# A mixer without outputs for its first sample: gate sums from a folded matrix

## The chip, the cores and the metric

The kernel runs on the 8 cores of one Trainium2 chip. Every core works on the same program with its own data and none waits for another. The metric is the device time of the slowest core, in microseconds (us).

## What is computed

Four layers run on `x` of shape (4, 192, 56, 56). Each core finishes half of one sample. The second layer's channel gate takes one set of numbers, `xg[0]`, from the *first* sample, whichever sample the core works on. So every core carries two samples (sample 0 and its own) through the first layer. What matters here:

```python
# layer 0, end (att: attention output, C=192, hidden 768)
x1 = x + proj_w @ att + proj_b
y  = x1 + c2_w @ gelu(c1_w @ x1 + c1_b) + c2_b
# layer 1: gate numbers of the first sample only
g  = wg1 @ y                                  # 32 rows
g  = relu((g - bn2_m) * bn2_g / sqrt(bn2_v + eps) + bn2_b).mean(axis=(2, 3))
xg = relu(tanh(g @ wg2.T + bg2)) + beta
s  = xg[0]                                    # sample 0 sets the filter
xp = y.reshape(n, c, 7, h // 7, 7, w // 7).mean(axis=(3, 5))   # own sample
```

Layers 2 and 3 then use `y` of the core's own sample.

## The kernel before, in words

The program is a row of stages; the one that changes is `mixer`, which computes `y` above, followed by `channel_gate`. The two samples' 384 channels lie as three tiles of 128 partitions: tile 0 is channels 0 to 127 of sample 0, tile 1 is channels 128 to 191 of sample 0 (lower 64 rows) and channels 0 to 63 of the own sample (upper 64 rows), tile 2 is the rest of the own sample. The image is cut into 7 pieces of 8 rows, 448 columns; a piece is a step.

Each engine has its own program, written in order, and semaphores join them. TensorE runs `project(s)` (attention projection), `expand(s)` (192 to 768 channels, both samples, six groups of 128), `mix(s)` (768 back to 192), and `gate(s)` (`wg1` times the finished output), in the order project 0, then for each step expand s, project s+1, gate s-1, mix s. ScalarE takes GELU of the hidden values into `hid` (`c_hid`), and ReLU of the gate with a running scale. VectorE adds bias and residual, writes `out` (`c_out`), pools it, sums the gate, and *cuts* values: `cut` splits an fp32 tile into a rounded part and the rest, so that `product` (L94) gets a near-fp32 result from three one-pass products. Other matmuls (`pe.matmul` on fp32 tiles directly) run as two passes each, so the trace shows two records for one of them.

`mix(s)` fills three PSUM banks of 448 columns: tile 0 with 18 split products, tile 2 with 18, and tile 1, the shared one, with plain products, L1449 for its lower 64 rows (sample 0) and L1450 for its upper 64 (own sample), in turns. Four banks `po` go round among projection and contraction, four banks `ph` among expansion and gate; `taken`, `gelu_done` and `gate_relu` say when one is free. Elsewhere one place matters: `channel_gate` ends with seven one-column products (L1668) that place its result in rows 0 to 95 and 96 to 127, then 0 to 63 and 64 to 127, then 0 to 31, 32 to 63 and 64 to 127; an output's rows are the columns of the array that make it. SP's queue loads inputs and weights, GpSimd's queue stores `out` of the own sample to `x1` and the pooled sums to `xp`.

Of the kernel before, what the change touches and what calls it, by code (L numbers as in the profile page):

```python
# [1226 lines left out]
def mixer(nc, x, att, proj_wT, c1_wT, c2_wT, vec, x1, xp, kept, later):  # L1227
# [3 lines left out]
    with ExitStack() as ctx:  # L1231
# [16 lines left out]
        hid_hi, hid_lo = sb("c_hidh", [128, 6, 2, CH]), sb("c_hidl", [128, 6, 2, CH])  # L1248
        w1 = hid[:, :, :, :].rearrange("p a b n -> p (a b n)")[:, 0:3 * F].rearrange("p (t o) -> p t o", t=3)
        out = [sb(f"c_out{i}", [128, 3, 8, PW]) for i in range(2)]  # L1250
        act = sb("c_act", [NF, CH])
        pool_sum = sb("c_pool", [128, 3, 7, 7])
# [9 lines left out]
        gate_loaded = sem("c_gate_loaded")  # L1262
        kept_loaded = sem("c_kept_loaded")
# [22 lines left out]
        gate_product = sem("c_gate_product")  # L1286
# [21 lines left out]
        slot = {key: 3 * i for i, key in enumerate(turn)}  # L1308
        place = {"project": (0, 1, 2), "mix": (0, 2, 1)}
        tenants = [("gelu", k + 1) for k in range(12)]  # L1310
        for s in range(1, NS2):
            tenants += [("gelu", 12 * s + k + 1) for k in range(12)] + [("relu", s)]
        tenants.append(("relu", NS2))
        hidden_at = lambda k: tenants.index(("gelu", k + 1))
        gate_at = lambda s: tenants.index(("relu", s + 1))

        @block.sync
        def _(sp):
            def load(s):
                o = s % 2  # L1320
                if s >= 2:
                    sp.wait_ge(taken, slot["project", s - 2] + 3)
                sl = slice(s * CH, (s + 1) * CH)
                sp.dma_start(ain[o][:, :, :], av[0, :, :, sl]).then_inc(in_loaded[o], 16)
                sp.dma_start(xin[o][:, :, :], xv[0, :, :, sl]).then_inc(in_loaded[o], 16)

            def keep():
                ident, vectors, gating, gate_w, qkv_wT, tempr, qkv_rows, fc1_wT, fc2_wT, in_wT, dts_wT, bc_wT = later
                tiles = lambda w: w.rearrange("(t p) o -> p t o", p=128)
                sp.dma_start(kept["idf"][:, :], ident).then_inc(kept_loaded, 16)  # L1330
                sp.dma_start(kept["vec"][:, :], vectors).then_inc(kept_loaded, 16)
                sp.dma_start(kept["q_w"][:, :, :], tiles(qkv_wT)).then_inc(kept_loaded, 16)
                sp.dma_start(kept["q_tr"][:, :], tempr.partition_broadcast(128)).then_inc(kept_loaded, 16)
                sp.dma_start(kept["q_vb"][:, :], qkv_rows[2 * C:3 * C].partition_broadcast(112)).then_inc(kept_loaded, 16)
                sp.dma_start(kept["j_w1"][:, :, :], tiles(fc1_wT)).then_inc(kept_loaded, 16)
                sp.dma_start(kept["j_w2"][:, :, :], tiles(fc2_wT)).then_inc(kept_loaded, 16)
                sp.dma_start(kept["f_w"][:, :, :], tiles(in_wT)).then_inc(kept_loaded, 16)
                sp.wait_ge(wide_set, 1)
                with nc.allow_non_contiguous_dma(reason="small matrices, once"):
                    sp.dma_start(kept["f_wt"][:, :, 0:KD * RANK], tiles(dts_wT)).then_inc(kept_loaded, 16)  # L1340
                    sp.dma_start(kept["f_wb"][:, :, :], tiles(bc_wT)).then_inc(kept_loaded, 16)

            sp.dma_start(wp[:, :, :], proj_wT.rearrange("(t p) o -> p t o", p=128)).then_inc(proj_loaded, 16)
            load(0)
            sp.dma_start(vecs[:, :], vec).then_inc(vec_loaded, 16)
            sp.dma_start(w1, c1_wT.rearrange("(t p) o -> p t o", p=128)).then_inc(w1_loaded, 16)
            sp.dma_start(kept["gating"][:, :], later[2]).then_inc(gate_loaded, 16)
            sp.dma_start(gw[:, :, :], later[3].rearrange("p (t o) -> p t o", t=2)).then_inc(gate_loaded, 16)
            load(1)
            sp.dma_start(w2[:, :, :], c2_wT.rearrange("(t p) o -> p t o", p=128)).then_inc(w2_loaded, 16)  # L1350
            for s in range(2, NS2):
                load(s)
                if s == 4:
                    keep()
            sp.wait_ge(kept_loaded, 16 * 10)

        @block.gpsimd
        def _(p):
# [3 lines left out]
            for s in range(NS2):  # L1362
                o = s % 2
                p.wait_ge(taken, slot["mix", s] + 3)
                for i, c in halves(s):
                    here = slice(8 * c, 8 * c + 8)
                    p.dma_start(x1[C * i:C * i + 64, here, :], out[o][hi, 1, :, :]).then_inc(stored[o], 16)
                    p.dma_start(x1[C * i + 64:C * i + C, here, :], out[o][:, 2, :, :]).then_inc(stored[o], 16)
            p.wait_ge(pooled, 3 * NCH)
            p.dma_start(paired(xp)[0], pool_sum[:, :, :, :].rearrange("p t a b -> p t (a b)")).then_inc(pool_stored, 16)  # L1370
            for o in range(2):
                p.wait_ge(stored[o], 16 * stores(NS2 - 1 - (NS2 - 1 - o) % 2))
            p.wait_ge(pool_stored, 16)

        @block.tensor
        def _(pe):
# [27 lines left out]
            def claim(n):  # L1404

                if n >= 4:
                    who, count = tenants[n - 4]
                    pe.wait_ge(gelu_done if who == "gelu" else gate_relu, count)
# [22 lines left out]

            def mix(s):
                key = ("mix", s)
                w = lambda k, cols: (w2_hi[:, k, cols], w2_lo[:, k, cols])
                h = lambda k, i: (hid_hi[:, k, i, :], hid_lo[:, k, i, :])
# [12 lines left out]
                for k in range(6):  # L1448
                    pe.matmul(bank(key, 1)[lo, 0:CH], w2[:, k, 128:192], hid[:, k, 0, :], start=k == 0, stop=k == 5)  # L1449
                    mm = pe.matmul(bank(key, 1)[hi, 0:CH], w2[:, k, 0:64], hid[:, k, 1, :], start=k == 0, stop=k == 5)  # L1450
                mm.then_inc(summed, 1)

            def gate(s):
                if s == 0:
                    pe.wait_ge(gate_loaded, 32)
                pe.wait_ge(taken, slot["mix", s] + 3)
                pg = claim(gate_at(s))
                pe.matmul(pg[0:NF, 0:CH], gw[:, 0, :], out[s % 2][:, 0, :, 3:3 + W], start=True, stop=False)
                pe.matmul(pg[0:NF, 0:CH], gw[lo, 1, :], out[s % 2][lo, 1, :, 3:3 + W], start=False, stop=True).then_inc(gate_product, 1)

            project(0)
            for s in range(NS2):
                expand(s)
                if s + 1 < NS2:
                    project(s + 1)
                if s:
                    gate(s - 1)
                mix(s)
            gate(NS2 - 1)

        @block.scalar
        def _(a):
# [5 lines left out]
            def relu(s):  # L1478
                a.wait_ge(gate_product, s + 1)
                if s == 0:  # L1480
                    a.wait_ge(norm_step, 4)
                else:
                    a.wait_ge(gate_summed, s)
                a.activation(act[:, :], ph[gate_at(s) % 4][0:NF, 0:CH], ACT.Relu, bias=s2[:, 1:2], scale=s2[:, 0:1]).then_inc(gate_relu, 1)

            a.wait_ge(w1_cut, 1)
            for s in range(NS2):
                if s:
                    a.wait_ge(summed, slot["mix", s - 1] + 3)
# [10 lines left out]
        def _(v):  # L1500
# [28 lines left out]
            def finish(s):  # L1529
# [3 lines left out]
                if s >= 2:  # L1533
                    v.wait_ge(stored[o], 16 * stores(s - 2))
                    v.wait_ge(gate_product, s - 1)
                for t in (0, 2, 1):
                    v.wait_ge(summed, k + place["mix"][t] + 1)
                    v.scalar_tensor_tensor(out[o][:, t, :, 3:3 + W], po[(k + place["mix"][t]) % 4][:, 0:CH].rearrange("p (h w) -> p h w", w=W),
                                           b2[:, t:t + 1], xa[o][:, t, :].rearrange("p (h w) -> p h w", w=W),
                                           ALU.add, ALU.add).then_inc(taken, 1)  # L1540
                v.wait_ge(taken, k + 3)
                for t in range(3):
                    v.tensor_reduce(pool_sum[:, t, s, :], out[o][:, t, :, 3:3 + W].rearrange("p h (a w) -> p a h w", w=8),
                                    AX.XY, ALU.add).then_inc(pooled, 1)
# [32 lines left out]
            for s in range(NS2):  # L1577
                for m in range(6):
                    cut_hidden(s, m)
                if s + 1 < NS2:  # L1580
# [2495 lines left out]
def mix_and_gate(nc, a, s, near):  # L4076

    mixer(nc, a["x"], s["att"], a["proj1_wT"], a["c1_wT"], a["c2_wT"], a["mix_vec"], s["x1"], s["xp"], near,
# [29 lines left out]
def weights(v, basis):  # L4108
# [34 lines left out]
        proj1_wT=two(l0["proj_w"].T), c1_wT=two(l0["c1_w"].T), c2_wT=l0["c2_w"].T,  # L4143
# [48 lines left out]
```

## Time and profile before

| what | us |
|---|---|
| median of 3 runs | 2244.73 |
| lowest, highest | 2237.93, 2301.09 |
| profiled execution | 2249.27 |
| its span, slowest core (core 2) | 2247.5 |
| spans of the eight cores | 2215.7 to 2247.5 |
| TensorE busy (share of the span) | 1792.3 (80%) |
| VectorE, ScalarE, GpSimd busy | 1530.0 (68%), 976.6 (43%), 555.7 (25%) |
| mixer, first operation to the next stage's first | 875.8 to 1114.4 |

The span runs from the first to the last instruction of a core; the execution's own time is a little longer. Busy shares are means over stages with different limits, so a change in one stage is read in that stage's own stretch. All rows below are of core 2.

### The profile page before, as it was taken

The page shows a single profiled execution, that of the slowest core. Times are in us where ns is not written, and L with a number is a line of the kernel's source. Part 1 is how long each engine was busy: PE and PEld are TensorE (multiplying, and loading weights), DVE is VectorE, ACT ScalarE, POOL GpSimd, SP SyncE. Part 2 cuts the span into 40 slices and gives each one's busy share as a digit, 9 for nine tenths or more (in the row PEclk, how much of TensorE's full clock was granted, in tenths as well). Part 3 has the DMA queues.
Part 4 walks back from the last instruction along what each step waited for, and adds up shares of the span by engine and source line. Part 5 has one row for each costly group of instructions (what it writes and reads, how often), then busy time and mean ns, then how long its engine had stood idle before and what let it go on. Part 6 is the DMA issues. An engine that isn't in the chain of part 4 may idle for free. (4 is left out here: it accounts for less than half of the span.)

```text
span 2247.5 us, 33968 instructions; the slowest of 8 cores (2215.7 to 2247.5 us)
## 1 busy us (share of the span) xinstructions
PE 1792.3 (80%) x13703; PEld 1114.0 (50%) x13703; DVE 1530.0 (68%) x1939; ACT 976.6 (43%) x1622; POOL 555.7 (25%) x405
## 2 busy tenths in 40 slices
PE   1934799999999985999778587578878895788885
PEld 1523778777777763766443454233333331344231
DVE  5329877887888853776443687652787464999883
ACT  1312365666666653222111344115541444766662
POOL 3007334444444500000032221330000101333440
PEclk9976778999999998999879799789989896787777
DMA  8992121112211003231035432420000224000003
GB/s 286 188 158 46 18 57 26 26 41 58 36 26 43 9 12 106 78 109 34 16 104 145 141 118 82 132 86 1 0 13 32 79 77 103 1 1 1 15 1 99
DMA packets 134253, 146.15 MB, mean 65 GB/s; under 512 B 77264, under 2 KB 127020, under 8 KB 133328
## 3 DMA queue, kind: packets, MB, share of 16 engines
q1 hardware_dynamic: 116784, 112.10, 18.9%
q0 software_dynamic: 6144, 20.03, 3.3%
q10 hardware_dynamic: 11168, 11.84, 2.8%
q8 instruction: 109, 1.79, 0.3%
q14 instruction: 48, 0.39, 0.1%
HBM read 89.19 MB, written 54.73 MB: 64 GB/s over the span
## 5 line engine op out<-in xcount | busy, mean ns | idle before, releaser
L94 PE MATMUL b_pc<-b_cuth,b_wdm 128*98 128x392 f32 x1248 | 418.4, 374 | 77.9 <-POOL b_wdm L619 48.9
L624 POOL TENSOR_TENSOR b_cutl<-b_cut,b_cuth 128x868 fp32r<-128x868 f32 x72 | 254.5, 3556 | 342.4 <-ACT b_cuth L793 342.4
L94 PEld LDWEIGHTS b_pc<-b_cuth,b_wdm 128*98 128x98 f32 x1248 | 217.4, 174 | 106.3 <-POOL b_wdm L619 62.2
L94 PE MATMUL b_pc<-b_cutl,b_wdm 128*98 128x392 f32 x624 | 222.4, 356 | 0.0
L842 ACT ACTIVATE b_band<-b_psel 124x392 f32<-124x392 f32 x320 | 141.6, 497 | 74.2 <-PE b_psel L735 70.2
L3805 DVE TENSOR_TENSOR_SCAN s_h<-s_da,s_h,s_pb 128x448 f32<-128x448 f32 (+1 forms) x126 | 134.3, 1107 | 0.5
L3844 POOL TENSOR_TENSOR s_dt<-s_dt,s_dtu 128x448 f32<-128x448 f32 x50 | 56.6, 1133 | 307.9 <-ACT s_dtu L3711 239.1
L820 ACT ACTIVATE b_at<-b_pbt 128x448 bf16<-128x448 bf16 x168 | 82.3, 546 | 80.0 <-PE b_pbt L715 79.9
L735 PE MATMUL b_psel<-b_at,b_sel 128*124 128x196 bf16 x704 | 101.8, 261 | 18.3 <-ACT b_band L842 12.5
L94 PEld LDWEIGHTS b_pc<-b_cutl,b_wdm 128*98 128x98 f32 x624 | 110.0, 176 | 5.2
L3605 PE MATMUL s_pd<-s_dtt,s_wd 48*128 48x448 f32 x100 | 86.4, 954 | 32.2 <-DVE s_dt L3825 16.7
L3787 DVE TENSOR_TENSOR s_pb<-s_dtu,s_pb 128x896 f32<-128x896 f32 (+1 forms) x75 | 79.6, 1062 | 38.8 <-PE s_pb L3625 37.4
L752 PE MATMUL b_po<-b_band,b_vt 124*32 124x112 f32 x2688 | 101.3, 277 | 0.8 <-DVE b_band L1118 0.8
L735 PEld LDWEIGHTS b_psel<-b_at,b_sel 128*124 128x124 bf16 x704 | 76.3, 139 | 44.5 <-ACT b_band L842 28.0
L1494 ACT ACTIVATE c_hid<-c_ph,c_vec 128x448 f32<-128x448 f32 x84 | 50.2, 633 | 109.5 <-PE c_ph L94 109.5
L2989 DVE SCALAR_TENSOR_TENSOR j_zc<-j_zt,kept_vec,j_zc 128x896 f32<-128x896 f32 x88 | 91.0, 1103 | 8.5 <-ACT j_zt L2930 8.5
L3723 ACT ACTIVATE s_da<-s_dt,s_vec 128x448 f32<-128x448 f32 (+1 forms) x150 | 89.7, 646 | 3.8 <-POOL s_dt L3844 3.4
L752 PEld LDWEIGHTS b_po<-b_band,b_vt 124*32 124x32 f32 x2688 | 78.2, 113 | 24.6 <-issue 23.3
L94 PE MATMUL c_ph<-c_xah,c_w 128*128 128x448 f32 (+1 forms) x336 | 83.5, 393 | 5.4 <-DVE c_xal L1505 5.4
L793 ACT ACTIVATE b_cuth<-b_cut 128x868 fp32r<-128x868 f32 x72 | 63.8, 938 | 53.6 <-DVE b_cut L969 33.8
L2508 PE MATMUL e_pc<-e_at,e_diag 128*128 128x448 f32 x144 | 56.1, 552 | 24.3 <-ACT e_at L2536 24.3
L3650 PE MATMUL s_py<-s_prod,s_idf 128*128 128x224 f32 (+1 forms) x176 | 63.2, 492 | 3.8 <-ACT s_yrow L3742 2.6
(687 smaller groups left out, 4256.7 us busy)
## 6 DMA issues: line engine op xcount, KB each, us to landing
b_qk<-mid_qkvp SPq DMA_DIRECT2D x48, 240.2 KB
a_seen<-in_x_all SPq DMA_DIRECT2D x6, 1568.0 KB, 12.0
d_vt<-mid_vd SPq DMA_DIRECT2D x60, 96.0 KB
mid_qkvp<-a_out SPq DMA_DIRECT2D x21, 248.0 KB, 12.0
mid_qkvp<-a_out ACTq DMA_DIRECT2D x21, 248.0 KB, 11.7
a_x<-in_x SPq DMA_DIRECT2D x7, 672.0 KB, 13.8
c_ain<-mid_att SPq DMA_DIRECT2D x7, 672.0 KB
c_xin<-in_x SPq DMA_DIRECT2D x7, 672.0 KB
```

What stands on the lines that cost most here:

```text
L94: mm = pe.matmul(dst, rounded(w[a]), rounded(x[b]), start=start and i == 0, stop=stop and i == 2)
L624: p.tensor_tensor(rounded(cut_lo[n % 2][:, c0:c1]), cut[n % 2][:, c0:c1], cut_hi[n % 2][:, c0:c1], ALU.subtract).then_inc(inputs_cut, 1)
L735: mm = pe.matmul(selection(h, x)[0:124, sl, (c - c0) * 196:(c - c0) * 196 + 196], selt[:, sl, c, :], at[:, dp, c, 28 * hf:28 * hf + 28, :] ...
L752: mm = pe.matmul(pO[32 * g:32 * g + 32, 112 * s:112 * s + 112], vt[:, 14 * hf + 4 * s + g + d, 32 * (h % 4):32 * (h % 4) + 32], band[:, d, ...
L793: a.activation(rounded(cut_hi[n % 2][:, c0:c1]), cut[n % 2][:, c0:c1], ACT.Copy).then_inc(inputs_rounded, 1)
L820: last = a.activation(at[:, dp, :, 8 * q:8 * q + 8, :], pbt[:, 448 * dp:448 * dp + 448].rearrange("p (n c i) -> p c n i", c=CL, i=NI), ACT ...
L842: a.activation(band[:, 2 * dp + sl, c0:c0 + 2, :, :, :, :].rearrange("p c t r a i -> p (c t r a i)"), selection(h, x)[0:124, sl, 0:392], A ...
L2989: v.scalar_tensor_tensor(dst, src, gw[:, t, k:k + 1], dst, ALU.mult, ALU.add).then_inc(tap_done, 1)
L3605: pe.matmul(img(pD[:, 0, 0:CH]), wd[:, k, 128 * u:128 * u + 128], src, start=True, stop=True).then_inc(step_done, 1)
L3723: last = a.activation(da[j % 4][:, e, 0:n], dt[g % RING][:, 0:n], ACT.Exp, scale=al[:, at:at + 1])
L3787: v.tensor_tensor(b, dtu[g % RING][:, 0:n].rearrange("p (o n) -> p o n", o=1).broadcast_to([128, 2, n]), b, ALU.mult).then_inc(b_used, 1)
L3805: v.tensor_tensor_scan(along(h[j % 4][:, e, 0:n]), along(da[j % 4][:, e, 0:n]), along(pB[j % 2][:, e, 0:n]), state, ALU.mult, ALU.add).the ...
```

## The change

The lower half of what the contraction makes, the output of sample 0, is no longer made: nothing but the gate sums and its pooled copy (which no later stage reads) used it. Since `wg1 @ y = wg1 @ x1 + (wg1 @ c2_w) @ hidden + wg1 @ c2_b`, the product `wg1 @ c2_w` is made once on the chip (`fold_gate`, kept in `gate_w`), and the gate comes straight from `x1` (in `xa`) and the hidden values, as 32 rows of the shared bank. ReLU reads that bank. The folded bias joins the ReLU's bias. The rounded parts of the hidden values are needed for one sample only.

```diff
-        hid_hi, hid_lo = sb("c_hidh", [128, 6, 2, CH]), sb("c_hidl", [128, 6, 2, CH])
+        hid_hi, hid_lo = sb("c_hidh", [128, 6, CH]), sb("c_hidl", [128, 6, CH])
...
-        slot = {key: 3 * i for i, key in enumerate(turn)}
-        place = {"project": (0, 1, 2), "mix": (0, 2, 1)}
...
+        size = {"project": 3, "mix": 2}
+        slot = {key: sum(size[who] for who, _ in turn[:i]) for i, key in enumerate(turn)}
+        place = {"project": (0, 1, 2), "mix": (None, 1, 0)}
+        tenants = [("gelu", k + 1) for k in range(12)] + [("fold", 1)] + [("gelu", k + 1) for k in range(12, 12 * NS2)]
...
             load(1)
+            sp.dma_start(contract[:, 0, :], c2_w[0:128, :]).then_inc(contract_loaded, 16)
+            sp.dma_start(contract[lo, 1, :], c2_w[128:C, :]).then_inc(contract_loaded, 16)
             sp.dma_start(w2[:, :, :], c2_wT.rearrange("(t p) o -> p t o", p=128)).then_inc(w2_loaded, 16)
...
+                for s in range(NS2):
+                    if k - 1 == slot["mix", s] + 1:
+                        pe.wait_ge(gate_relu, s + 1)
...
+            def fold_gate():
+
+                pe.wait_ge(gate_loaded, 32)
+                pe.wait_ge(contract_loaded, 32)
+                pe.wait_ge(vec_loaded, 16)
+                pg = claim(fold_at)
+                for k in range(6):
+                    col, put = slice(128 * k, 128 * k + 128), slice(NF * k, NF * k + NF)
+                    pe.matmul(pg[:, put], contract[:, 0, col], gw[:, 0, :], start=True, stop=False)
+                    pe.matmul(pg[:, put], contract[lo, 1, col], gw[lo, 1, :], start=False, stop=True)
+                pe.matmul(pg[0:NF, 6 * NF:6 * NF + 1], gw[:, 0, :], b2[:, 0:1], start=True, stop=False)
+                pe.matmul(pg[0:NF, 6 * NF:6 * NF + 1], gw[lo, 1, :], b2[lo, 1:2], start=False, stop=True).then_inc(gate_folded, 1)
...
-                free(key, 0)
+                free(key, 2)
                 for k in range(6):
                     pe.wait_ge(hid_cut, 6 * s + k + 1)
-                    mm = product(pe, bank(key, 0)[:, 0:CH], w(k, slice(0, 128)), h(k, 0), k == 0, k == 5)
-                mm.then_inc(summed, 1)
-                free(key, 2)
-                for k in range(6):
-                    mm = product(pe, bank(key, 2)[:, 0:CH], w(k, slice(64, 192)), h(k, 1), k == 0, k == 5)
+                    mm = product(pe, bank(key, 2)[:, 0:CH], w(k), h(k), k == 0, k == 5)
                 mm.then_inc(summed, 1)
                 free(key, 1)
+                if s == 0:
+                    pe.wait_ge(fold_copied, 1)
+                both = bank(key, 1)
+                pe.matmul(both[0:NF, 0:CH], gw[:, 0, :], xa[o][:, 0, :], start=True, stop=False)
+                pe.matmul(both[0:NF, 0:CH], gw[lo, 1, :], xa[o][lo, 1, :], start=False, stop=False)
                 for k in range(6):
-                    pe.matmul(bank(key, 1)[lo, 0:CH], w2[:, k, 128:192], hid[:, k, 0, :], start=k == 0, stop=k == 5)
-                    mm = pe.matmul(bank(key, 1)[hi, 0:CH], w2[:, k, 0:64], hid[:, k, 1, :], start=k == 0, stop=k == 5)
+                    pe.matmul(both[0:NF, 0:CH], gate_w[:, k, :], hid[:, k, 0, :], start=False, stop=k == 5)
+                    mm = pe.matmul(both[hi, 0:CH], w2[:, k, 0:64], hid[:, k, 1, :], start=k == 0, stop=k == 5)
                 mm.then_inc(summed, 1)
-
-            def gate(s):
...
-                pe.matmul(pg[0:NF, 0:CH], gw[:, 0, :], out[s % 2][:, 0, :, 3:3 + W], start=True, stop=False)
-                pe.matmul(pg[0:NF, 0:CH], gw[lo, 1, :], out[s % 2][lo, 1, :, 3:3 + W], start=False, stop=True).then_inc(gate_product, 1)
...
-                cut(hid[:, m, :, :], hid_hi[:, m, :, :], hid_lo[:, m, :, :], (hid_masked, 6 * s + m + 1), hid_cut)
+                cut(hid[:, m, 1, :], hid_hi[:, m, :], hid_lo[:, m, :], (hid_masked, 6 * s + m + 1), hid_cut)
...
+            def take_fold():
+                pg = ph[fold_at % 4]
+                v.wait_ge(gate_folded, 1)
+                v.wait_ge(norm_step, 4)
+                v.scalar_tensor_tensor(s2[:, 1:2], pg[0:NF, 6 * NF:6 * NF + 1], s2[:, 0:1], s2[:, 1:2], ALU.mult, ALU.add)
+                v.tensor_copy(gate_w[:, :, :], pg[:, 0:6 * NF].rearrange("p (k o) -> p k o", o=NF)).then_inc(fold_copied, 1)
```

`finish` makes two outputs and two pooled sums in place of three, ReLU reads the shared bank, and the pooled sums are stored by two transfers instead of one.

On TensorE, between the projection and the contraction of a step (`c_gw` holds `wg1`; a row is one matmul with its output's shape):

```order
-L1401 MATMUL c_po<-c_ain,c_wp 64x448
-L1402 MATMUL c_po<-c_ain,c_wp 64x448
-L1458 MATMUL c_ph<-c_out,c_gw 32x448
-L1459 MATMUL c_ph<-c_out,c_gw 32x448
+L1409 MATMUL c_po<-c_ain,c_wp 64x448
+L1410 MATMUL c_po<-c_ain,c_wp 64x448
 L94 MATMUL c_po<-c_hidh,c_w 128x448
```

The gate of the step before is gone from here; the contraction follows the projection directly.

On TensorE, the shared bank at the end of a contraction (`c_gate_w` is the folded matrix):

```order
-L1449 MATMUL c_po<-c_hid,c_w 64x448
-L1450 MATMUL c_po<-c_hid,c_w 64x448
+L1468 MATMUL c_po<-c_xa,c_gw 32x448
+L1469 MATMUL c_po<-c_xa,c_gw 32x448
+L1471 MATMUL c_po<-c_hid,c_gate_w 32x448
+L1472 MATMUL c_po<-c_hid,c_w 64x448
+L1471 MATMUL c_po<-c_hid,c_gate_w 32x448
```

Two gate products open the bank, and where six pairs of 64 and 64 rows stood, six pairs of 32 and 64 rows stand.

On TensorE, the last of the folding's rows, in the first step between expansion and projection:

```order
+L1448 MATMUL c_ph<-c_gw,c_contract 128x32
+L1449 MATMUL c_ph<-c_gw,c_contract 128x32
+L1450 MATMUL c_ph<-c_vec,c_gw 32x1
+L1451 MATMUL c_ph<-c_vec,c_gw 32x1
 L94 MATMUL c_po<-c_ainh,c_wp 128x448
```

The projection of the second step, which followed the expansion, now stands behind 14 small products.

## Rows read from the trace of the kernel before

**Rows 1.** Busy us (and instructions) by stretch; then granted clock, DMA share, GB/s.
```profile
899.00:1105.00 206.00, 205.77 (x1056) 142.03 (x1056) 139.57 (x177) 55.81 (x91) 7.70 (x14) 0.98 0.21 62
...
1809.00:1812.50 3.50, 3.50 (x18) 0.68 (x16) 1.40 (x3) 2.31 (x3) 0.00 (x0) 1.00 0.03 8
1122.00:1129.00 7.00, 4.03 (x28) 3.40 (x26) 2.10 (x10) 0.00 (x0) 0.00 (x0) 0.50 0.01 2
```

**Rows 2.** TensorE's timeline, one step: start us, us, operation, rows*columns of weights, count.
```profile
974.85 0.59 PE L1402 MATMUL c_po<-c_ain,c_wp 128*64 128x448 f32 x1
...
975.28 0.54 PE L1402 MATMUL c_po<-c_ain,c_wp 128*64 128x448 f32 x1
975.75 0.95 PE L1458 MATMUL c_ph<-c_out,c_gw 128*32 128x448 f32 x2
...
977.51 0.48 PE L94 MATMUL c_po<-c_hidh,c_w 128*128 128x448 f32 x1
...
984.92 0.59 PE L1449 MATMUL c_po<-c_hid,c_w 128*64 128x448 f32 x1
984.92 0.59 PE L1450 MATMUL c_po<-c_hid,c_w 128*64 128x448 f32 x1
...
989.11 0.54 PE L1450 MATMUL c_po<-c_hid,c_w 128*64 128x448 f32 x1
989.58 0.47 PE L94 MATMUL c_ph<-c_xah,c_w 128*128 128x448 f32 x1
...
1005.54 0.95 PE L1458 MATMUL c_ph<-c_out,c_gw 128*32 128x448 f32 x2
```

**Rows 3.** TensorE's timeline, the channel gate's placing products, stretches under 0.1 us.
```profile
1127.43 0.26 PE L1668 MATMUL g_pg<-g_yo,kept_idf 96*32 96x1 f32 x2
...
1127.63 0.27 PE L1668 MATMUL g_pg<-g_yo,kept_idf 96*64 96x1 f32 x2
...
1127.93 0.27 PE L1668 MATMUL g_pg<-g_yo,kept_idf 96*32 96x1 f32 x4
...
1128.13 0.37 PE L1668 MATMUL g_pg<-g_yo,kept_idf 96*64 96x1 f32 x2
```

**Rows 4.** TensorE's timeline, one-column products of the feed-forward stage.
```profile
1508.48 0.38 PE L2750 MATMUL j_p<-kept_vec,kept_j_w 128*128 128x1 f32 x2
1508.79 0.38 PE L2751 MATMUL j_p<-kept_vec,kept_j_w 64*128 64x1 f32 x2
1509.10 0.38 PE L2750 MATMUL j_p<-kept_vec,kept_j_w 128*128 128x1 f32 x2
```

**Rows 5.** The mixer's two ends: timelines, transfers, and landings of L1350 and L1368.
```profile
DMA packets 3893, 5.60 MB, mean 233 GB/s; under 512 B 416, under 2 KB 3509, under 8 KB 3893
...
882.56 2.75 SPq L1350 DMA_DIRECT2D c_w<-in_c_wT  x1
...
c_w<-in_c_wT SPq DMA_DIRECT2D x1, 576.0 KB, 13.9
...
901.36 0.75 DVE L1503 CAST c_w<-c_w 128x1152 fp32r<-128x1152 f32 x1
...
917.93 0.48 PE L94 MATMUL c_po<-c_hidh,c_w 128*128 128x448 f32 x1
...
1001.38 1.24 ACT L1494 ACTIVATE c_hid<-c_ph,c_vec 128x448 f32<-128x448 f32 x2 [0.25 <-PE c_ph L94]
1007.42 0.72 ACT L1484 ACTIVATE c_act<-c_ph,near_g_s 32x448 f32<-32x448 f32 x1 [4.81 <-PE c_ph L1459]
...
1104.62 0.54 PE L1450 MATMUL c_po<-c_hid,c_w 128*64 128x448 f32 x1
...
1106.72 0.56 POOL L1368 DMA_DIRECT2D mid_x<-c_out  x1
DMA to landing us min/median/max: 2.3/2.4/7.1
...
1114.45 0.14 DVE L1686 MEMSET g_ones<- 32x96 f32 x1 [5.27 <-PEq L117]
```

More of the change, by code:

```diff
@@ L1224, in gate_tensors, with mixer @@
     return near
-def mixer(nc, x, att, proj_wT, c1_wT, c2_wT, vec, x1, xp, kept, later):
+def mixer(nc, x, att, proj_wT, c1_wT, c2_wT, c2_w, vec, x1, xp, kept, later):
     with ExitStack() as ctx:
@@ L1247, in mixer @@
         hid = sb("c_hid", [128, 6, 2, CH])
-        hid_hi, hid_lo = sb("c_hidh", [128, 6, 2, CH]), sb("c_hidl", [128, 6, 2, CH])
+        hid_hi, hid_lo = sb("c_hidh", [128, 6, CH]), sb("c_hidl", [128, 6, CH])
         w1 = hid[:, :, :, :].rearrange("p a b n -> p (a b n)")[:, 0:3 * F].rearrange("p (t o) -> p t o", t=3)
-        out = [sb(f"c_out{i}", [128, 3, 8, PW]) for i in range(2)]
+        contract = sb("c_contract", [128, 2, F])
+        gate_w = sb("c_gate_w", [128, 6, NF])
+        out = [sb(f"c_out{i}", [128, 2, 8, PW]) for i in range(2)]
         act = sb("c_act", [NF, CH])
-        pool_sum = sb("c_pool", [128, 3, 7, 7])
+        pool_sum = sb("c_pool", [128, 2, 7, 7])
         ph = [pt(f"c_ph{i}") for i in range(4)]
@@ L1307, in mixer @@
             turn += [("project", s + 1)] * (s + 1 < NS2) + [("mix", s)]
-        slot = {key: 3 * i for i, key in enumerate(turn)}
-        place = {"project": (0, 1, 2), "mix": (0, 2, 1)}
[L1310 to L1313, printed above, removed]
+        size = {"project": 3, "mix": 2}
+        slot = {key: sum(size[who] for who, _ in turn[:i]) for i, key in enumerate(turn)}
+        place = {"project": (0, 1, 2), "mix": (None, 1, 0)}
+        tenants = [("gelu", k + 1) for k in range(12)] + [("fold", 1)] + [("gelu", k + 1) for k in range(12, 12 * NS2)]
         hidden_at = lambda k: tenants.index(("gelu", k + 1))
-        gate_at = lambda s: tenants.index(("relu", s + 1))
+        fold_at = tenants.index(("fold", 1))
         @block.sync
@@ L1363, in _ @@
                 o = s % 2
-                p.wait_ge(taken, slot["mix", s] + 3)
+                p.wait_ge(taken, slot["mix", s] + 2)
                 for i, c in halves(s):
                     here = slice(8 * c, 8 * c + 8)
[L1367 to L1370, printed above, removed]
+                    p.dma_start(x1[C * i:C * i + 64, here, :], out[o][hi, 0, :, :]).then_inc(stored[o], 16)
+                    p.dma_start(x1[C * i + 64:C * i + C, here, :], out[o][:, 1, :, :]).then_inc(stored[o], 16)
+            p.wait_ge(pooled, 2 * NCH)
+            p.dma_start(xp[C:C + 64, :], pool_sum[hi, 0, :, :].rearrange("p a b -> p (a b)")).then_inc(pool_stored, 16)
+            p.dma_start(xp[C + 64:2 * C, :], pool_sum[:, 1, :, :].rearrange("p a b -> p (a b)")).then_inc(pool_stored, 16)
             for o in range(2):
                 p.wait_ge(stored[o], 16 * stores(NS2 - 1 - (NS2 - 1 - o) % 2))
-            p.wait_ge(pool_stored, 16)
+            p.wait_ge(pool_stored, 32)
         @block.tensor
@@ L1463, in _ @@
                 expand(s)
+                if s == 0:
+                    fold_gate()
                 if s + 1 < NS2:
                     project(s + 1)
-                if s:
-                    gate(s - 1)
                 mix(s)
-            gate(NS2 - 1)
         @block.scalar
@@ L1488, in _ @@
                 if s:
-                    a.wait_ge(summed, slot["mix", s - 1] + 3)
+                    a.wait_ge(summed, slot["mix", s - 1] + 2)
                 for m in range(6):
@@ L1534, in finish @@
                     v.wait_ge(stored[o], 16 * stores(s - 2))
-                    v.wait_ge(gate_product, s - 1)
-                for t in (0, 2, 1):
+                for t, part in ((2, ALL), (1, hi)):
                     v.wait_ge(summed, k + place["mix"][t] + 1)
-                    v.scalar_tensor_tensor(out[o][:, t, :, 3:3 + W], po[(k + place["mix"][t]) % 4][:, 0:CH].rearrange("p (h w) -> p h w", w=W),
-                                           b2[:, t:t + 1], xa[o][:, t, :].rearrange("p (h w) -> p h w", w=W),
+                    v.scalar_tensor_tensor(out[o][part, t - 1, :, 3:3 + W], po[(k + place["mix"][t]) % 4][part, 0:CH].rearrange("p (h w) -> p h w", w=W),
+                                           b2[part, t:t + 1], xa[o][part, t, :].rearrange("p (h w) -> p h w", w=W),
                                            ALU.add, ALU.add).then_inc(taken, 1)
-                v.wait_ge(taken, k + 3)
-                for t in range(3):
-                    v.tensor_reduce(pool_sum[:, t, s, :], out[o][:, t, :, 3:3 + W].rearrange("p h (a w) -> p a h w", w=8),
+                v.wait_ge(taken, k + 2)
+                for t, part in ((2, ALL), (1, hi)):
+                    v.tensor_reduce(pool_sum[part, t - 1, s, :], out[o][part, t - 1, :, 3:3 + W].rearrange("p h (a w) -> p a h w", w=8),
                                     AX.XY, ALU.add).then_inc(pooled, 1)
@@ L4076, in mix_and_gate @@
 def mix_and_gate(nc, a, s, near):
-    mixer(nc, a["x"], s["att"], a["proj1_wT"], a["c1_wT"], a["c2_wT"], a["mix_vec"], s["x1"], s["xp"], near,
+    mixer(nc, a["x"], s["att"], a["proj1_wT"], a["c1_wT"], a["c2_wT"], a["c2_w"], a["mix_vec"], s["x1"], s["xp"], near,
           (a["ident"], a["vectors"], a["gating"], a["gate_w"], a["qkv2_wT"], a["tempr"], a["qkv2_b"], a["fc1_wT"], a["fc2_wT"], a["in_wT"], a["dts_wT"], a["bc_wT"]))
@@ L4142, in weights @@
         dm_wT=l0["dm_w"].transpose(1, 2, 3, 0), dm_b=l0["dm_b"], rel_bias=l0["rel_bias"], tap_sel=selector(), tap_block=column_block(),
[L4143 removed]
+        proj1_wT=two(l0["proj_w"].T), c1_wT=two(l0["c1_w"].T), c2_wT=l0["c2_w"].T, c2_w=l0["c2_w"],
         ident=np.eye(128, dtype=np.float32),
```

24 lines of the change are left out of this document (12 added, 12 removed).

## Prediction

> **What bounds the kernel now.** I read the busy time by stretch first, then TensorE's timeline through one step of the mixer, then the small products behind it, last the waits at its two ends. The change touches the mixer alone. From 899 to 1105 us TensorE is busy 205.77 of 206.00 us at a mean granted clock of 0.98 (1.00 being 2.4 GHz), while VectorE works 139.57 and ScalarE 55.81 us of it [rows 1]. So here a microsecond of TensorE is a microsecond of the kernel, and one on VectorE or ScalarE is worth nothing. Busy time itself says little about cost, since products overlap; what I add up is the distance from one start to the next.
>
> One step runs in the order gate of the step before, contraction (mix), expansion, projection, and then the next gate: 975.75 to 1005.54 us, 29.79 us [rows 2]. The parts that change are these. The gate, two products 32 wide, takes 975.75 to 977.51, 1.76 us, 0.88 each. The contraction takes 977.51 to 989.58, 12.07 us: first 36 split products 128 wide, to 984.92, 7.41 us or 0.206 each; then 12 plain products 64 wide, to 989.58, 4.66 us. A plain product has two passes. In that last part the two halves of a bank run side by side: L1449 and L1450 both start at 984.92, and the 24 passes cost only 4.66 us, 0.78 for each pair of products.
>
> **The change part by part.** *Removed: the first sample's 18 split products.* 18 x 0.206 = 3.7 us stay of the 7.41, and since a change of shape remains at either end (0.09 each, see below), I take 3.80. Gain 3.6 us a step.
>
> *Moved: the gate.* The same two gate products now read xa instead of the finished output and open the shared bank, 1.76 us as before. In six of seven steps that is a swap. In the seventh the old gate read what the last contraction (last start 1104.62) had made, and so ran behind it, beside the stores that end the stage, while the new one stands ahead of it; so 1.76 us join the path once [rows 2, 5].
>
> *Changed: the shared bank.* Where 64-wide products for the lower and the upper 64 rows alternated, there is now a 32-wide product (gate_w, rows 0 to 31) and a 64-wide one (rows 64 to 127). Column by column they are still apart, so the question on which the sign hangs is whether two *different* widths run side by side. Rows 2 never show it. The nearest rows are the seven one-column products that place the gate, at half clock [rows 3]. One 32-wide product takes from 1127.43 to the next at 1127.63, 0.20 us. Two of them, in two column groups, take the same: 1127.93 to 1128.13, 0.20. The 64-wide product that follows (1128.13) makes rows 64 to 127 from columns that neither of the two touches, and yet it starts only when both are through. The first one, at 1127.63, makes rows 0 to 63 and likewise waits for the 32-wide product of rows 96 to 127. Equal widths share the array, unequal ones queue. I take that.
>
> What a queued product costs: a lone 32-wide one 0.88 us (half of the gate's 1.76, change of shape included); a 64-wide one 0.43 from its first to its second pass (974.85 to 975.28) and 0.47 to the next shape (975.75), 0.90 together [rows 2]. Six times 0.88 + 0.90 = 10.68 us in place of 4.66.
>
> The Trainium skill, TensorEngine Tiling (Array Packing), section Tiling Modes, says that "Changing tiling mode (not just tile) drains the TensorE"; it speaks against this change. Rows 3 agree with it; the sum by that rule is the one below.
>
> New contraction: 3.80 + 1.76 + 10.68 = 16.24 us. Seven of them 113.7 us. Before: seven at 12.07 and six gates at 1.76, 95.05 us. Net **+18.6 us**. Bounds: if the passes of the two products alternate one by one, as L1449 and L1450 do, all 24 pay 0.47, 11.28 us, 4.2 us more over seven steps; if a pass costs 0.38, as in the pairs (984.92 to 989.11, 11 passes), and only the change of shape adds 0.09 (0.47 less 0.38) to each product, 12 x 0.85 = 10.2 us, 3.4 less.
>
> *Added once: folding the matrices.* 12 products with 128-column weights and 32 moving columns, and two small ones, in the first step between expansion and projection, where TensorE has no gap. The nearest rows are the same kind with one moving column at full clock: 128 rows, then 64 rows, 0.31 each (1508.48, 1508.79, 1509.10) [rows 4]. 14 x 0.31 = **4.3 us**; 31 more columns at 0.38/448 us are 0.026 a pass and at most 0.7 together, and nothing hides them for certain, so 4.3 to 5.0.
>
> *Costed at nothing.* The halved cutting on VectorE, two outputs instead of three, the smaller reductions: VectorE has 66 us to spare. The ReLU now holds a bank that the next contraction opens: ScalarE's last GELU ends at 1002.62, 0.72 of ReLU (its row at 1007.42) brings 1003.3, and TensorE leaves the projection only at 1005.54 [rows 2, 5]; without these 2.2 us of cover the wait would be their shortfall. The two loads of the contraction matrix, 576 KB like w2, go ahead of w2 in SP's queue. w2 was issued at 882.56, landed 13.9 later at 896.5 and was read at 901.36; 576 KB more at the stretch's 233 GB/s are 2.5 us, so it now lands near 899.0. That leaves 2.4 us; past them VectorE would start its cuts late, and the first contraction, at 917.93 and 4.3 later now, is what would wait for them [rows 5]. The scale and fold copies on VectorE lie inside projection 1. At the end the same store ends the stage: the last contraction at 1104.62, the store issued at 1106.72, landing up to 7.1 later, next stage's first operation at 1114.45 [rows 5]. The two stores of the pooled sums fall into that time.
>
> Sum: 18.6 + 4.3 = **+22.9 us**. The profiled execution took 2249.3 us (span 2247.5 and 1.8 around it), so 2272.2. The median of the runs shown is 4.5 lower, 2244.7, and the forecast on it is **2268 us**, 1.0% slower. A measurement of this kernel tells about 2%, some 45 us, from no change.
>
> **The rivals.** *Unequal widths do run side by side.* Then the bank keeps its 4.66 us, a contraction is 3.80 + 1.76 + 4.66 = 10.22, seven are 71.5, which is 23.5 less than 95.05, and with the folding the kernel is 19.2 us faster: 2225. For it: no columns are shared, L1449 and L1450 show the engine pairing products out of the order in which they are written, and rows 3 are one column long at half clock, where most of a product is its weight load. Against it: in rows 3 the equal widths pair under the very same conditions. It decides from the first pair on: L1472 starting with L1471 or 0.88 later. 17%. The Trainium skill, in the same section, says that different tiles load and multiply in parallel; rows 3 agree with that for equal widths alone.
>
> *The clock falls.* Per step 1.76 + 10.68 = 12.4 us would now be one narrow product at a time. Were the granted clock halved for it, as it is at 1122 to 1129 us, where TensorE works 4.03 of 7.00 us [rows 1], each step would take 12.4 us more: 87 us over seven, 2355 us, slower by 4.9%; from four such steps on it passes 2%. Against it: TensorE has no idle time here, and at 1809 to 1812.5, products 32 and 64 wide without a pause, the clock is 1.00 [rows 1]; those come in pairs, though. 4%.
>
> **How the numbers follow.** Queued widths at full clock 78%, side by side 17%, the clock 4%, the rest 1%. The likeliest case alone spans 2258 to 2279: 3.4 less or 4.2 more, 0.7 of folding, and 6 us by which the executions shown differ among themselves. That is some 74% of the chance, so the range goes down into the first rival, to 2224, which leaves out the faster half of it and the clock. Faster by over 2% would need 45 us, more than all 18 removed products and the gates are worth (7 x 3.6 + 6 x 1.76 = 36): 1%. Slower by over 2%: the clock and a rest, 5%. Within 2%: 94%.
>
> **What will show it.** Starts of L1471 and L1472 in one step: 0.88 and 0.90 apart, 10.7 us for twelve; paired starts mean the first rival. Split products of a contraction 3.8 us long. L1448 to L1451 some 4.3 us, once. Steps of 29.79 + 2.4 = 32.2 us, at a clock of 1.00. TensorE without a gap in steps two to seven; a gap ahead of L94's first contraction product would be the ReLU's bank, one in step 1 the late w2. The stage after beginning some 23 us later than 1114.45. I am wrong if the pairing is, or if a wait appears where I set none.

## The result, and the profile after

The changed kernel takes **2266.8 us** (median of 6 runs, 2262.22 to 2273.4) against 2238.06 before (6 runs beside it, 2234.34 to 2301.09). The ratio is 1.0133 with a 95% interval of 1.0106 to 1.016: slower by 24 to 36 us, and less than 2%. The forecast was 2268 us. Of before, 2301.09 belongs to a state in which part of the cores run at a lower clock, and the ratio leaves it out. The profiled execution of after took 2273.40 us, its span is 2271.6 (core 2).

The first view is again busy time by stretch, on core 2: stretch, its length, then TensorE's matmuls, its weight loads, VectorE, ScalarE, GpSimd (with counts), granted clock, DMA share, GB/s. It answers to [rows 1]: the whole run of products, the folding, the 3.65 us behind it, the six steps and the last contraction, and one shared bank.

```profile
899.00:1125.00 226.00, 226.00 (x956) 123.43 (x954) 101.92 (x162) 54.97 (x91) 7.70 (x14) 0.99 0.16 52
910.52:914.87 4.35, 4.35 (x30) 3.82 (x29) 1.57 (x3) 0.95 (x2) 0.00 (x0) 1.00 0.01 4
914.87:918.52 3.65, 3.65 (x10) 2.29 (x8) 0.47 (x2) 0.00 (x0) 0.00 (x0) 0.54 0.00 0
920.38:1125.00 204.62, 204.62 (x846) 107.51 (x844) 92.85 (x142) 46.69 (x78) 7.70 (x14) 1.00 0.18 57
988.37:1000.70 12.33, 12.33 (x30) 2.24 (x29) 3.52 (x5) 0.00 (x0) 0.00 (x0) 1.00 0.24 91
```

TensorE has no gap in 226 us, so every microsecond added to it is a microsecond of the stage; VectorE, now at 101.92, is further from being the bound than before. The third row is the one that the prediction didn't have: behind the folding the clock is close to half, though TensorE is busy all the time.

One step on TensorE's timeline, core 2, the rows that answer to [rows 2]: start us, us, operation, rows*columns of weights, output, count.

```profile
984.57 0.48 PE L94 MATMUL c_po<-c_hidh,c_w 128*128 128x448 f32 x1
...
988.37 0.94 PE L1468 MATMUL c_po<-c_xa,c_gw 128*32 128x448 f32 x2
989.24 0.94 PE L1469 MATMUL c_po<-c_xa,c_gw 64*32 64x448 f32 x2
990.11 0.94 PE L1471 MATMUL c_po<-c_hid,c_gate_w 128*32 128x448 f32 x2
990.98 0.96 PE L1472 MATMUL c_po<-c_hid,c_w 128*64 128x448 f32 x2
991.87 0.94 PE L1471 MATMUL c_po<-c_hid,c_gate_w 128*32 128x448 f32 x2
...
999.80 0.96 PE L1472 MATMUL c_po<-c_hid,c_w 128*64 128x448 f32 x2
1000.70 0.47 PE L94 MATMUL c_ph<-c_xah,c_w 128*128 128x448 f32 x1
...
1016.66 0.48 PE L94 MATMUL c_po<-c_hidh,c_w 128*128 128x448 f32 x1
```

"x2" already tells it: both passes of a product stand in one row, because nothing comes between them, where before the two halves of a bank alternated pass by pass. The products start 0.87 and 0.90 apart, never together. Split products 3.80 us, gate 1.74, twelve queued products 10.59, and the step 32.09.

The folding and what follows it, on the same timeline; no row of before shows this place with a folding, and projection 1 ran there from 914.16 to 917.93 at a clock of 1.00 (columns as in the first view):

```profile
914.16:917.93 3.77, 3.77 (x20) 2.02 (x18) 3.42 (x5) 0.84 (x2) 0.00 (x0) 1.00 0.00 0
```

After:

```profile
910.64 0.30 PE L1448 MATMUL c_ph<-c_gw,c_contract 128*128 128x32 f32 x2
910.87 0.41 PE L1449 MATMUL c_ph<-c_gw,c_contract 64*128 64x32 f32 x2
911.20 0.41 PE L1448 MATMUL c_ph<-c_gw,c_contract 128*128 128x32 f32 x2
...
914.57 0.22 PE L1450 MATMUL c_ph<-c_vec,c_gw 128*32 128x1 f32 x2
914.72 0.22 PE L1451 MATMUL c_ph<-c_vec,c_gw 64*32 64x1 f32 x2
914.87 0.51 PE L94 MATMUL c_po<-c_ainh,c_wp 128*128 128x448 f32 x1
915.19 0.57 PE L94 MATMUL c_po<-c_ainl,c_wp 128*128 128x448 f32 x1
...
920.38 0.48 PE L94 MATMUL c_po<-c_hidh,c_w 128*128 128x448 f32 x1
```

Folding 4.23 us (910.64 to 914.87), 0.34 for a product with 32 moving columns and 0.15 for one with a single column. Then the projection's records are 0.57 long where later ones are 0.36, and projection 1 takes 5.51 us instead of 3.77.

Last the things costed at nothing and the stage's end [rows 5]. The transfer of `w2` (`c_w`) in the list of transfers, its size and the median us from issue to landing:

```profile
c_w<-in_c_wT SPq DMA_DIRECT2D x1, 576.0 KB, 12.1
```

And on the timeline of all engines its issue, its cut on VectorE, the ReLU of a step on ScalarE, the last product, the last stores and the next stage's first operation.

```profile
877.84 4.80 SPq L1352 DMA_DIRECT2D c_contract<-in_c_w  x1
...
883.42 0.67 SPq L1354 DMA_DIRECT2D c_w<-in_c_wT  x1
...
898.15 0.75 DVE L1516 CAST c_w<-c_w 128x1152 fp32r<-128x1152 f32 x1
...
1013.62 0.70 ACT L1497 ACTIVATE c_act<-c_po,near_g_s 32x448 f32<-32x448 f32 x1
...
1124.30 0.97 PE L1472 MATMUL c_po<-c_hid,c_w 128*64 128x448 f32 x2
...
1126.82 0.56 POOL L1372 DMA_DIRECT2D mid_x<-c_out  x1
...
1128.12 0.56 POOL L1375 DMA_DIRECT2D mid_xp<-c_pool  x1
...
1132.67 0.14 DVE L1707 MEMSET g_ones<- 32x96 f32 x1 [4.73 <-PEq L117]
```

`w2` was there at 895.5 (883.42 + 12.1) and cut from 898.15; the ReLU ends at 1014.32, 2.34 us before the next contraction at 1016.66. Neither is waited for.

The mixer's four parts, worked out from each core's first and last starts, as means of the eight cores:

| part | before | after |
|---|---|---|
| first operation to the first expansion | 21.88 | 22.34 |
| first expansion to the first contraction | 18.15 | 24.33 |
| first contraction to the last product's start | 186.58 | 204.34 |
| last product to the next stage | 8.84 | 7.96 |
| mixer | 235.45 | 258.97 |

So +17.8 in the contractions, +6.2 in the stretch with the folding, +23.5 in all.

### The profile page after: what moved, and what is told of

It reads as the page before. It is cut to its first block and busy times, and to the rows that moved or that the text cites. A ratio compares the mean times of both kernels' runs of the same rounds, so it can differ in the third digit from the quotient of the medians.

```text
span 2271.6 us, 33760 instructions; the slowest of 8 cores (2235.2 to 2271.6 us)
## 1 busy us (share of the span) xinstructions
PE 1808.1 (80%) x13605; PEld 1081.6 (48%) x13605; DVE 1497.7 (66%) x1927; ACT 975.9 (43%) x1622; POOL 555.6 (24%) x406
## 3 DMA queue, kind: packets, MB, share of 16 engines
q8 instruction: 108, 1.77, 0.3%
## 5 line engine op out<-in xcount | busy, mean ns | idle before, releaser
L94 PE MATMUL b_pc<-b_cuth,b_wdm 128*98 128x392 f32 x1248 | 409.9, 367 | 81.7 <-POOL b_wdm L619 51.2
L94 PEld LDWEIGHTS b_pc<-b_cuth,b_wdm 128*98 128x98 f32 x1248 | 210.3, 169 | 111.3 <-POOL b_wdm L619 63.5
L752 PEld LDWEIGHTS b_po<-b_band,b_vt 124*32 124x32 f32 x2688 | 77.4, 112 | 24.2 <-issue 22.9
L94 PE MATMUL a_ps<-a_xhi,a_wf 128*128 128x448 f32 (+1 forms) x224 | 63.5, 421 | 4.1 <-DVE a_xlo L329 4.1
```

Of the source, the lines that this page charges most:

```text
L94: mm = pe.matmul(dst, rounded(w[a]), rounded(x[b]), start=start and i == 0, stop=stop and i == 2)
L752: mm = pe.matmul(pO[32 * g:32 * g + 32, 112 * s:112 * s + 112], vt[:, 14 * hf + 4 * s + g + d, 32 * (h % 4):32 * (h % 4) + 32], band[:, d, ...
```

## The experiments

Theory: what the change costs is that a 32-wide and a 64-wide product don't share the array, though their columns are apart. The rival: they fail to pair for another reason (two different matrices as weights, one of them just made by VectorE; the products with `xa` in the same bank; the order in which they are written), and equal widths would not help. A second question is how much of the loss is the missing overlap and how much the change of width itself. All kernels below start from the changed one; where a time has an interval, it is against the kernel before on the same chip (2236.97, 18 runs).

**Both halves 64 wide.** `gate_w` and a copy of `wg1` get 32 columns of zeros, which GpSimd writes once, and VectorE puts the values in; the order of the products stays.

```diff
...
-                    pe.matmul(both[0:NF, 0:CH], gate_w[:, k, :], hid[:, k, 0, :], start=False, stop=k == 5)
+                    pe.matmul(both[lo, 0:CH], gate_w[:, k, :], hid[:, k, 0, :], start=False, stop=k == 5)
                     mm = pe.matmul(both[hi, 0:CH], w2[:, k, 0:64], hid[:, k, 1, :], start=k == 0, stop=k == 5)
```

> The folded gate matrix and wg1 are padded with zero columns from 32 to 64, so the lower product of every pair in the shared bank is as wide as the upper one; results are the same. Widths theory (unequal widths queue, equal ones share the array): the six pairs go back from 10.6 us to about 4.7 us a step, a contraction from 16.2 to about 10.2 us, seven steps give back 7 x 6.0 = 42 us: about 19 us faster than before, ratio near 0.991. Rival (the products queue because the lower one takes its weights from another tile, or adds onto a bank that other products opened): nothing changes by the padding, a step stays at 32.1 us and the ratio near 1.012.

2220.57 us (8 runs), ratio 0.993, interval 0.9908 to 0.9953; the mixer is 217.2 us, 18.2 shorter than before. TensorE's timeline, core 1:

```profile
996.53 0.96 PE L1472 MATMUL c_po<-c_xa,c_gw_wide 128*64 128x448 f32 x2
997.42 0.96 PE L1473 MATMUL c_po<-c_xa,c_gw_wide 64*64 64x448 f32 x2
998.32 0.59 PE L1475 MATMUL c_po<-c_hid,c_gate_w 128*64 128x448 f32 x1
998.32 0.59 PE L1476 MATMUL c_po<-c_hid,c_w 128*64 128x448 f32 x1
998.74 0.54 PE L1475 MATMUL c_po<-c_hid,c_gate_w 128*64 128x448 f32 x1
...
1002.98 0.48 PE L94 MATMUL c_ph<-c_xah,c_w 128*128 128x448 f32 x1
```

The same products on the same data, half of one made of zeros, start together, and the six pairs take 4.66 us (998.32 to 1002.98) where they took 10.59. *More* columns make the mixer 41.8 us shorter than the changed kernel's.

**Three groups of 32.** The own sample's 64-wide product is made in two of 32, so that every product of the bank is 32 wide.

```diff
-                    mm = pe.matmul(both[hi, 0:CH], w2[:, k, 0:64], hid[:, k, 1, :], start=k == 0, stop=k == 5)
+                    pe.matmul(both[64:96, 0:CH], w2[:, k, 0:32], hid[:, k, 1, :], start=k == 0, stop=k == 5)
+                    mm = pe.matmul(both[96:128, 0:CH], w2[:, k, 32:64], hid[:, k, 1, :], start=k == 0, stop=k == 5)
```

> The gate stays 32 wide; the own sample's 64-wide product of each pair is split into two 32-wide ones (rows 64 to 95 and 96 to 127), so 18 products of one width replace 12 of two. Widths theory: all three run side by side, a triple takes what a pair took, 0.78 us, the bank about 4.7 us: ratio near 0.991, although six products were added. Rival (another weight tile or the bank's opening makes them queue): the gate product still stands alone, 0.75 to 0.88, and the two 32-wide ones pair, 0.75 to 0.88: 9.0 to 10.6 us a bank, ratio 1.007 to 1.012. If 64 wide is what matters for sharing: three in a row, about 15 us, ratio above 1.02.

2224.41 us (9 runs), ratio 0.9926, interval 0.9902 to 0.9949; mixer 217.3. Timeline, core 4:

```profile
995.94 0.56 PE L1471 MATMUL c_po<-c_hid,c_gate_w 128*32 128x448 f32 x1
995.95 0.56 PE L1472 MATMUL c_po<-c_hid,c_w 128*32 128x448 f32 x1
995.96 0.56 PE L1473 MATMUL c_po<-c_hid,c_w 128*32 128x448 f32 x1
996.34 0.54 PE L1471 MATMUL c_po<-c_hid,c_gate_w 128*32 128x448 f32 x1
```

Three at once, 0.38 to 0.40 a round. Of the two widths tried it is their equality that counts, not 64, and not the number of products.

**The two widths apart.** All six 32-wide products first, then all six 64-wide ones: one change of width in place of eleven.

```diff
                 for k in range(6):
                     pe.matmul(both[0:NF, 0:CH], gate_w[:, k, :], hid[:, k, 0, :], start=False, stop=k == 5)
+                for k in range(6):
                     mm = pe.matmul(both[hi, 0:CH], w2[:, k, 0:64], hid[:, k, 1, :], start=k == 0, stop=k == 5)
```

> The same products in another order: all 32-wide ones of the shared bank first, then the six 64-wide ones, so the width changes once in the bank and not twelve times. It parts the price of the changes from the price of running alone. Widths theory: 12 changes at 0.09 and the longer first passes (0.41 to 0.43 against 0.375) go, running alone stays: 24 passes at 0.375 = 9.0 us plus the ends, in place of 10.6: 1.4 us a step, some 10 us in all, ratio near 1.008. If the changes were the whole price, the bank would come down to about 4.7 us and the ratio to 0.991.

2265.02 us (5 runs), ratio 1.013, interval 1.0087 to 1.0172. The mixer is 248.6, 10.4 shorter than after, as expected; the time of the whole kernel hardly shows these 10 us, its interval is 19 us wide and lies just above the 1.008 expected. Timeline, core 6:

```profile
980.19 4.70 PE L1471 MATMUL c_po<-c_hid,c_gate_w 128*32 128x448 f32 x12
984.82 4.72 PE L1473 MATMUL c_po<-c_hid,c_w 128*64 128x448 f32 x12
989.48 0.47 PE L94 MATMUL c_ph<-c_xah,c_w 128*128 128x448 f32 x1
```

Twelve passes take 4.63 us of the one width and 4.66 of the other, 0.39 each: alone, each group costs what both together cost when paired. Against two passes at 0.39, the 0.87 to 0.90 between starts in after leave some 0.1 us for each change of width. So of the 5.93 us by which a shared bank grew (10.59 less 4.66), 4.63 are the missing overlap (9.29 less 4.66) and 1.30 the changes of width. The rival has fallen with the two kernels above: the same matrices and the same products with `xa`, in the same order, paired as soon as the widths were equal.

**Wide and early.** Equal widths, the two products with `xa` set opposite products of the own sample instead of ahead of all, and the folding moved to where TensorE waited before the first expansion, with its matrix loaded ahead of the second piece.

```diff
+                for j in range(8):
+                    mm = pe.matmul(both[lo, 0:CH], lower[j][0], lower[j][1], start=j == 0, stop=j == 7)
+                    if j < 6:
+                        pe.matmul(both[hi, 0:CH], w2[:, j, 0:64], hid[:, j, 1, :], start=j == 0, stop=j == 5)
...
             project(0)
+            fold_gate()
             for s in range(NS2):
```

> A version meant to beat both: 64-wide pairs as in the padded run; the two wg1 products (both 128 rows now, the extra rows of wg1 being zero) also stand opposite own-sample products, so the bank is eight lower against six upper products of one shape, about 6.1 us in place of 1.75 + 4.66; and the folding moves ahead of the first expansion, where TensorE waits 5.4 us for VectorE, with the contraction matrix loaded ahead of the second piece. Expected against the padded run: 7 x 0.3 = 2 us from the bank, and 4.2 us of folding less what sticks out of the gap (at half clock it takes about 7 us, so 0 to 2 us). About 4 to 6 us faster than the padded run, ratio to before near 0.989. Rival: the matrix lands late (behind w1) and the first expansion starts later by it; then the gain of the move is lost, ratio near 0.991 or above.

**2215.9 us** (6 runs), ratio 0.9899, interval 0.9872 to 0.9925: the fastest median, below that of before and that of the changed kernel. Mixer 209.8, 25.6 shorter than before and 7.4 shorter than with the padding alone, more than expected. Timeline, core 4, the folding and the first expansion, then the end of a shared bank:

```profile
891.65 0.38 PE L1455 MATMUL c_ph<-c_gw,c_contract 128*128 128x32 f32 x2 [0.90 <-issue]
...
896.01 0.26 PE L1458 MATMUL c_ph<-c_vec,c_gw 64*32 64x1 f32 x2
896.59 0.71 PE L94 MATMUL c_ph<-c_xah,c_w 128*128 128x448 f32 x1 [0.32 <-DVE c_xal L1524]
...
996.46 0.59 PE L1477 MATMUL c_po<-c_xa,c_gw_wide 128*64 128x448 f32 x1
996.46 0.59 PE L1479 MATMUL c_po<-c_hid,c_w 128*64 128x448 f32 x1
...
1001.02 1.67 PE L1477 MATMUL c_po<-c_hid,c_gate_w 128*64 128x448 f32 x4
1002.61 0.47 PE L94 MATMUL c_ph<-c_xah,c_w 128*128 128x448 f32 x1
```

The wait before the first expansion, 5.43 us before and 3.96 in after (core 2), is 0.32 here, filled by the folding. The first expansion starts at half clock here (896.59 to 902.27, 0.50 on core 4), but so it did in before (899.23 to 905.41, 0.50 on core 2), and from there to the first contraction it takes 18.0 us against the 18.15 of before (means of the eight cores), so a fall behind the folding costs nothing in this place. The bank takes 6.15 us instead of 6.45. These are two edits in one kernel, so a further one takes the first alone.

**Opposite alone.** Padding and the eight-against-six order, the folding left behind expansion 1.

```diff
             project(0)
-            fold_gate()
             for s in range(NS2):
                 expand(s)
+                if s == 0:
+                    fold_gate()
```

(The diff is against the kernel above.)

> The kernel with both halves padded to 64 columns, and its two products with xa no longer alone ahead of the six pairs: eight products for the lower half (the second of xa with 64 rows) run opposite six for the upper half. The folding stays behind expansion 1, and the loads keep their order: it is one of the two edits of the wide-and-early kernel, by itself. That kernel's shared bank took 6.15 us where the padded one's takes 6.45; if the two edits of it simply add, this alone makes the mixer 7 x 0.30 = 2.1 us shorter than the padded kernel's 217.2, about 215, and the early folding is worth the other 5.3 of the 7.4 us. If instead the second product with 64 rows pushes the pairs apart, the bank is 6.45 or longer and the whole 7.4 us belong to the early folding. The clock behind the folding is at half for some 3.5 us here as well, if it is the run of 32-column products that causes it.

One run, 2227.7 us, too few to set against 2220.57. Its mixer is 214.1 us, 3.1 shorter than with the padding alone, the contractions 160.94 against 163.04, which is the 2.1 that was expected; the wide-and-early kernel has the same 160.92. The other 1.0 lies at the beginning, where the cores also differ without an edit. The early folding by itself (with its load order) is then 214.1 less 209.8, 4.3 us, one less than expected. It is a difference of two single executions whose cores need 18.7 to 24.9 us for the stage's beginning alone, so its last us is not certain. Both kernels run the second product with `xa` over 128 rows, not 64 as the expectation has it, so what a product of 64 rows would do opposite one of 128 is not shown.

**The folding spread out.** The half clock behind the folding was in none of the terms. The folding's products are written between the projection's instead of in a row.

```diff
                 product(pe, bank(key, 0)[:, 0:CH], w(0, slice(0, 128)), a(0), True, False)
+                piece(0)
                 pe.matmul(bank(key, 1)[:, 0:CH], wd[:, :], ain[o][:, 1, :], start=True, stop=False)
+                piece(1)
                 product(pe, bank(key, 2)[:, 0:CH], w(2, slice(64, 192)), a(2), True, False)
+                piece(2)
+                piece(3)
...
```

> The changed kernel with nothing altered but the place of the folding's products: instead of fourteen in a row between expansion 1 and projection 1, they are written between the products of projection 1, two or four after each group of wide ones. Behind the folding of the changed kernel all eight cores show a granted clock of 0.53 to 0.56 for 3.65 us though TensorE has no gap, and projection 1 takes 5.51 us on core 2 where it took 3.77 before. Theory A, it is the unbroken run of products with 32 moving columns that lets the clock fall: spread out, the clock stays at 1.00, folding and projection together take 4.23 + 3.77 = 8.0 us, perhaps 0.5 more for changes of shape, and the mixer is some 1.5 us shorter. Theory B, the fall has nothing to do with these products (it belongs to the beginning of the stage, or to the plain fp32 products of the projection): the clock is at half in the same place, folding and projection take the 9.74 us of now, and the mixer keeps its length. Theory C, the narrow products count whatever stands between them: the clock falls somewhat later, into the contraction, at the same cost. The time of the kernel, 2267, can't tell 1.7 us; the trace does.

One run, 2266.27 us. Busy time by stretch, as above: core 2 from the projection's start, then the stretch behind it,

```profile
908.07:914.57 6.50, 6.50 (x36) 5.06 (x34) 1.47 (x3) 0.84 (x2) 0.00 (x0) 1.00 0.01 3
914.57:920.57 6.00, 6.00 (x20) 4.18 (x21) 3.99 (x7) 0.00 (x0) 0.00 (x0) 0.52 0.09 12
...
906.24:914.50 8.26, 8.26 (x47) 6.02 (x45) 2.25 (x6) 0.83 (x2) 0.00 (x0) 1.00 0.01 2
```

and in the last row core 7, the only one whose clock stayed at 1.00: there folding and projection take 8.26 us. On the other seven the clock falls at the end of these products or just behind them; on core 2 they take 9.38 (908.07 to 917.45) and the split products behind 5.71 instead of 3.80. Theory A falls as it was worded, an unbroken run isn't needed; theory C holds on seven cores of eight. Why core 7 kept its clock is open. The mixer is 258.5 long against 259.0, so spreading them gains nothing that can be told. Theory B is held by no trace: in before, projection 1 on core 2 ran at 1.00 in the same place, and in every kernel here that folds behind expansion 1 in one run (after, padded, three groups, widths apart, opposite) all eight cores show a granted clock between 0.50 and 0.61 for the 3.65 us behind it (on some the fall comes while the folding still runs: 0.78 over it on core 3 of the padded kernel). In the wide-and-early kernel, whose folding stands elsewhere, projection 1 takes 3.76 to 3.77 us on all eight cores, as in before. So the fall belongs to the folding's products; what it is about them isn't shown.

## Why the prediction held, and where it did not

*The pairing* was the question on which the sign hung, and it went as taken: unequal widths queue, from the first pair on. A shared bank of 10.59 us stands against the forecast 10.68, a contraction of 16.13 (984.57 to 1000.70) against 16.24. The seven one-column products at half clock [rows 3] were enough to tell, because they showed both cases side by side. The rule that the prediction quoted from the Trainium skill, TensorEngine Tiling (Array Packing), section Tiling Modes, that a change of tiling mode drains TensorE, agrees with these starts: a product of the other width begins only when the one before is through, and each change costs some 0.1 us besides. Its first rival, pairing, would have been right with equal widths: the padded kernel's 18.2 us gained are near the 19.2 that it gave, and that kernel is what the change could have been.

*The folding* cost 4.23 us against 4.3. *The gate* cost 1.74 against 1.76.

*The clock rival* was refuted where it was looked for: 12.33 us of narrow products one at a time run at 1.00, as do the 4.63 us of 32-wide products in the kernel with the widths apart. But the clock did fall, in a place that the prediction priced at full speed: behind the folding, whose rows [rows 4] had been read for their duration alone. This is the term that was mis-sized: the folding costs 6.2 us between the first expansion and the first contraction, not 4.3, and nearly all of the 1.9 over is projection 1 at half clock (1.74 on core 2). The trace of before held the sign a few us behind those rows. There are twelve one-column products in a row, and TensorE has no gap in them or behind them; the two stretches of core 2, in the columns of the first view, are the products and a stretch that begins 0.79 us later.

```profile
1508.48:1512.21 3.73, 3.73 (x26) 3.55 (x25) 0.00 (x0) 3.60 (x3) 3.73 (x8) 1.00 0.00 0
1513.00:1516.00 3.00, 3.00 (x5) 1.01 (x3) 1.64 (x3) 0.00 (x0) 3.00 (x5) 0.50 0.00 0
```

The same fall comes within 1.4 us of these products on seven of the eight cores of before; on core 4 the clock stays at 1.00. A step of the rival's working was off too: with the 22.9 us of the sum counted in, two steps of 12.4 us at half clock, not four, would have passed 2% (47.7 us against 45).

*Costed at nothing*: VectorE, the ReLU's bank and the late `w2` are indeed waited for nowhere. Counted from the stage's first operation (875.89 and 871.97), `w2` lands 23.6 us in, 3.0 later than the 20.6 of before, where 2.5 were forecast, and the cut that reads it comes 2.6 us after that. The stage's end, taken as unchanged, is 0.9 us shorter on the mean; which store ends it wasn't tried.

*The sum* came out at +23.5 us in the mixer against +22.9: contractions 17.8 instead of 18.6, folding and clock 6.2 instead of 4.3, the beginning +0.5, the end -0.9. On core 2 the next stage begins at 1132.67, 18.2 later than the 1114.45 of before and not the 23 that were to be seen; the mixer began 3.9 us earlier in this execution, and counted from its first operation the difference is 22.1. The whole kernel is slower by 24 to 36 us by its interval, 28.7 by the medians. What lies between 23.5 and that isn't located: outside the mixer the mean of the cores is 1996.2 against 1994.4 us, and the metric is the slowest core, whose place changes from run to run. The 2268 came as near to 2266.8 as it did partly because the median of before shown at first was 6.7 us above the one measured beside after.

## What to carry to other kernels

Before cutting columns from one of two products that share TensorE, look whether their shapes stay equal: a pair of 64 and 64 columns cost 0.78 us here, 32 and 64 cost 1.77, and padding the 32 with zeros brought 0.78 back. Read side-by-side work by the starts, never by counts or busy time: a step with 18 fewer products was 2.3 us longer. A small job placed once is best put where the engine waits anyway (here worth 4.3 us), and what runs *behind* it belongs to its price.

## What the runs showed of the hardware

- Plain products in different columns overlap pass by pass when their widths are equal: 2 at 64 or 3 at 32 in 0.38 us a pass of 448 columns. At 32 beside 64 they take turns, 0.87 to 0.90 a product, some 0.1 us of it for the change.
- The granted clock can fall to half without a gap on TensorE: behind fourteen products of 32 and 1 moving columns (4.23 us, clock 1.00 while they ran) it stood at 0.53 to 0.56 for 3.65 us on all eight cores of the changed kernel. In before it stood at 0.50 from 1513 to 1516 us, behind twelve products of one moving column (3.73 us at 1.00, core 2). Products 32 columns *wide* with 448 moving columns kept 1.00 over 4.63 us. The busy share was full in all of these. The Trainium skill, TensorE: Matmul & The Clock Gate, Part 1: The HAM clock gate, says that the gate goes by how busy the engine has been lately; here TensorE's busy row was full ahead of the fall, so that row would not have foretold it.
